# Group-normalised box ratio: mean from a projected column, sums behind each chunk, variance on the band matrices

**Profile.** The page is one execution under the profiler, slowest core; times in us unless marked ns, Lnnn a source line. Parts: engine busy times, 40 slices in busy tenths (PEclk is TensorE's granted clock), DMA queues, the critical chain, the costliest instruction groups (busy, mean ns, idle before and its releaser), DMA issues.

```text
span 324.0 us, 3866 instructions; the slowest of 8 cores (320.3 to 324.4 us)
## 1 busy us (share of the span) xinstructions
PE 253.3 (78%) x1214; PEld 133.3 (41%) x1214; DVE 247.3 (76%) x496; ACT 171.5 (53%) x261; POOL 88.2 (27%) x137
## 2 busy tenths in 40 slices
PE   0053508999999978979899999999996765999960
PEld 0043505545555544533354545555452322444520
DVE  1778486479898728846879998989898699999440
ACT  3441725344354244456436757675755958999430
POOL 3949291031230324300321310131021212224110
PEclk9999999999999999995999999999999987799995
DMA  7999330158998134581027857627650562578993
GB/s 179 295 330 242 107 89 27 51 196 175 219 255 263 55 120 159 173 261 43 18 61 170 204 95 211 113 56 118 215 89 18 96 99 35 77 125 129 126 149 89
DMA packets 26416, 44.79 MB, mean 138 GB/s; under 512 B 7258, under 2 KB 20920, under 8 KB 26397
## 3 DMA queue, kind: packets, MB, share of 16 engines
q1 hardware_dynamic: 21389, 33.49, 36.2%
q0 software_dynamic: 5008, 11.07, 21.9%
HBM read 13.43 MB, written 19.45 MB: 101 GB/s over the span
## 4 chain that ended last, share of the span: by engine, by line
PE 43%; DVE 30%; DMA 9%; ACT 7%; SPq 4%; issue 4%; DVEq 0%; ACTq 0%
PE ps_md L1380 26%; DMA stg<-in_xP 5%; DVE sums L1202 5%; PE ps_nums L1281 5%; PE ps_md L1281 4%; DVE hl L1202 3%; PE ps_nums L1349 2%; DVE ef L1053 2%; DVE sums L1179 2%; SPq L574 2%; DMA xin<-in_xP 2%; DVE xin L1239 2%; DVE st L1142 1%; PE ps_nums L1287 1%; ACT xq L883 1%
## 5 line engine op out<-in xcount | busy, mean ns | idle before, releaser
L1380 PE MATMUL ps_md<-hl,w 128*128 128x448 f16 (+1 forms) x378 | 80.5, 358 | 2.7 <-DVE w L1128 2.7
L1380 PE MATMUL ps_md<-sh,w 128*128 128x448 f16 (+3 forms) x294 | 64.1, 358 | 4.5 <-ACT x L873 4.5
L574 POOL DMA_DIRECT2D sh<-hl x84 | 40.4, 489 | 96.4 <-PE ps_md L1380 86.6
L873 ACT ACTIVATE x<-ps_md,yb 128x448 f32<-128x448 f32 x42 | 26.3, 633 | 54.1 <-PE ps_md L1380 45.7
L1380 PEld LDWEIGHTS ps_md<-hl,w 128*128 128x128 f16 x378 | 37.1, 99 | 39.6 <-DVE w L1128 4.1
L1380 PEld LDWEIGHTS ps_md<-sh,w 128*128 128x128 f16 (+1 forms) x294 | 28.5, 99 | 33.4 <-ACT x L873 5.5
L1142 DVE BATCH_NORM_STATS2 st<-x 128x6 f32<-128x464 f32 x42 | 26.2, 635 | 17.4 <-ACT x L873 17.4
L1281 PE MATMUL ps_md<-sums,cst 128*128 128x448 f32 x60 | 26.6, 541 | 0.9 <-DVE edge L1223 0.9
L1281 PE MATMUL ps_nums<-sums,cst 128*128 128x448 f32 x60 | 26.6, 540 | 0.6 <-DVE w L1239 0.6
L1202 DVE TENSOR_TENSOR_SCAN sums<-xq 128x464 f32<-128x464 f32 x24 | 25.2, 1107 | 0.0
L980 DVE BATCH_NORM_STATS2 st<-xin 128x6 f32<-128x448 f32 x27 | 15.0, 613 | 10.0 <-DMA xin<-in_xP 10.0
(11 more groups left out here) (187 smaller groups left out, 403.9 us busy)
## 6 DMA issues: line engine op xcount, KB each, us to landing
out_xP<-x SPq DMA_DIRECT2D x13, 703.5 KB, 5.6
xin<-in_xP SPq DMA_DIRECT2D x9, 672.0 KB, 6.7
sh<-hl SPq DMA_DIRECT2D x84, 56.0 KB, 2.6
out_xP<-w POOLq DMA_DIRECT2D x5, 703.5 KB, 7.8
out_xP<-xin POOLq DMA_DIRECT2D x4, 703.5 KB, 7.2
out_xP<-stg POOLq DMA_DIRECT2D x4, 703.5 KB, 7.3
sums<-in_xP SPq DMA_DIRECT2D x4, 672.0 KB, 13.5
hl<-stg SPq DMA_DIRECT2D x3, 672.0 KB, 8.0
```

Source lines behind the costliest of these rows:

```text
L574: eng.dma_start(sh[row:row + EACH, SLOT[c], parts, 2:2 + CPX], hl[place:P:SHIFT_PERIOD, tiles, src_parts, a:a + CPX]).then_inc(ready[SLOT[ ...
L873: nc.scalar.activation(x1_rows(n, c), pixels(ps_m[m % 2][:, a:a + CPX]), ACT.Identity, bias=yb[:, n:n + 1], scale=1.0 / WS).then_inc(s_me, 1)
L1380: last = nc.tensor.matmul(ps_m[m % 2][:, 0:CPX + e], w16[0:k_rows, i, f, wpart, n * P:(n + 1) * P], rhs, start=(t == 0), stop=(t == len(te ...
```

**Old kernel.**

| What | Value |
|---|---|
| Time, median of 3 | 327.92 us (326.77 to 328.05) |
| Profiled execution: span of its slowest core | 324.4 us |
| TensorE matmul busy | 253.3 us, 78% |
| VectorE busy | 247.3 us, 76% |
| ScalarE busy | 171.5 us, 53% |
| GpSimd busy | 88.2 us, 27% |
| Chain that ended last | PE 43%, DVE 30%, DMA 9%, ACT 7% |

**Computes.**

```python
# layer 0
x = x + conv_gate(_gn(x))      # shifted x @ w_h, x @ w_c, softmax gate from their mean, @ w_p
# layer 1
y = _gn(x)                     # 32 groups: (x - mean) / sqrt(var + eps), over pixels and 12 channels
s = box_sum(y, axis=W, 5)
num = box_sum(s * s, axis=C, 20)
d = box_sum(box_sum(y * y, axis=W, 5), axis=C, 20)
x = x + nan_to_num(num / (d * taps_per_pixel), nan=1.0)
```

**Modification.** The mean of x1 no longer comes from x1: a second extra column in front of the first chunk of the projection holds the (shifted) channel means of x, and gives the channel mean of x1. The pads of x1 get the group mean, so that centred squares and box sums need no variance. Three x1 buffers are used in a ring; box sums and square sums are kept in seven slots (five of their own, two in the weights' arena), and the ratio is written over the square sums. The variance comes from sums that ScalarE accumulates while it squares (for chunks 4 to 6 of image 0 in an extra pass, `stat`); its reciprocal scales the band matrices and, on ScalarE, the edge rows. The box part of image 0 now leaves one chunk, 6, behind the last projection instead of two.

```diff
-            "project:1.0 keep:1.0 read:2 project:1.1 keep:1.1 project:1.2 keep:1.2 window:0@1",
...
+            "project:0.0 keep:0.0 read:0 project:0.1 keep:0.1 read:1 project:0.2 keep:0.2 apart1 project:1.0 mean1 "
+            "read:2 pads:0 pads:1 pads:2 store:0 keep:1.0 z:0.0 window:0 project:1.1 z:0.1 keep:1.1 z:0.2 energy:0 ssq:0 "
+            "project:1.2 keep:1.2 store:1 read:3",
+        ) + tuple(
+            f"z:{c - 1}.0 window:{c - 1} project:{c}.0 z:{c - 1}.1 keep:{c}.0 z:{c - 1}.2 energy:{c - 1} project:{c}.1 "
+            f"keep:{c}.1 project:{c}.2 keep:{c}.2 ssq:{c - 1} store:{c} read:{c + 2}" for c in range(2, 4)) + (
...
+            f"z:{c + 6}.0 window:{c + 6} project:{c}.0 keep:{c}.0 z:{c + 6}.1 z:{c + 6}.2 tile:{c}.0 energy:{c + 6} "
+            f"project:{c}.1 keep:{c}.1 ssq:{c + 6} tile:{c}.1 escale:{c + 1} edge:{c + 1} project:{c}.2 keep:{c}.2 "
+            f"tile:{c}.2 edges:{c + 2} store:{c + 7}" for c in range(3, 6)) + (
...
+            "vsum:1 tile:6.0 tile:6.1 vprod:1 rs2:1 escale:7 tile:6.2 edge:7 window:13",
+        ) + tuple(f"edges:{d + 2} escale:{d + 1} dens:{d} logs:{d} nums:{d} edge:{d + 1} ratio:{d} " +
+                  {CHUNKS: "energy:13 ssq:13"}.get(d, "") for d in range(CHUNKS, 2 * CHUNKS))
...
+        def ring_free(eng, d):
+
+            if d >= RING:
+                eng.wait_ge(s_s, KT * (d - RING + 1))
+                eng.wait_ge(s_st[(d - RING) % CHUNKS], 16 * ((d - RING) // CHUNKS + 1))
...
-                    nc.vector.bn_stats(st1[:, n, c, :], x1[:, c, n, LEAD:ROW]).then_inc(s_st1, 1)
...
+                        nc.vector.tensor_scalar(cols1[:, n, :], ps_m[m % 2][:, 0:2], 1.0 / WS, None,
+                                                ALU.mult).then_inc(s_mc, 1)
...
+                    nc.scalar.activation(to, x1[:, c % RING, n, LEAD:ROW], ACT.Square,
+                                         bias=nb1[:, img, n:n + 1], scale=1.0, **total).then_inc(ready, 1)
...
+                elif what == "escale":
+
+                    b = c % len(edges_of)
+                    same = list(range(b, c + 1, len(edges_of)))
+                    act.wait_ge(s_rs, c // CHUNKS + 1)
+                    for by, copied in enumerate((s_e, s_ep)):
+                        wait(act, copied[b], 16 * sum(len(copied_by(d)[by]) for d in same))
+                    e = edges_in(c)[0:EDGE_N, :, :]
+                    nc.scalar.activation(e, e, ACT.Copy, scale=rs2[0:EDGE_N, c // CHUNKS, KT:KT + 1]).then_inc(s_es, 1)
...
+                    for kt in range(KT):
+                        ins = nc.vector.tensor_scalar(bands[c][:, kt, :], k("band32"), rs2[:, c, kt:kt + 1], None,
+                                                      ALU.mult)
+                    ins.then_inc(s_bd, 1)
```

More of the change, by code:

```diff
@@ L105, in constant_blob @@
     put("band32", box[0:P, 0:P])
-    rows, _ = edge_rows(C)
+    for m, members in enumerate(slabs + [3 * rest]):
+        for k in range(KT):
+            one = (c[k * P:(k + 1) * P, None] == np.array(members)[None, :])
+            if one.any():
+                put(f"place{k}{m}", np.pad(one.astype(np.float64), ((0, 0), (0, P - len(members)))), 1)
+    rows, _ = edge_rows(C)
+    of_row = np.zeros(P, int) - 1
+    for k, first, count, row in rows:
+        of_row[row:row + count] = k * P + first + np.arange(count)
+    for k in range(KT):
+        near = (of_row >= 0)[None, :] * (c[k * P:(k + 1) * P, None] // per == of_row[None, :] // per)
+        if near.any():
+            put(f"rows{k}0", near.astype(np.float64), 1)
     for m in range(KT):
@@ L237, in build @@
[L237 to L247, removed]
@@ L248, in build @@
-        image1_sums += [ratio_rows(stg_flat[:, 0:KT * SLAB])]
-        image1_sums += [hl[:, :, part, 0:2 * SLAB].bitcast(f32) for part in range(2)]
+        edge = sb("edge", [P, 2, 2, SLAB])
+        ONE = 2 * KT * SLAB
+        slots = [held[:, s, :, :, :] for s in range(FIXED)]
+        slots += [arena[:, s * ONE:(s + 1) * ONE].rearrange("p (q t n) -> p q t n", q=2, t=KT)
+                  for s in range(CHUNKS - FIXED)]
+        stg_flat = stg[:, :, :, :, :].rearrange("p s t k n -> p (s t k n)").bitcast(f32)
@@ new lines, in build @@
+        bands = [a.rearrange("p (t n) -> p t n", t=KT) for a in (
+            part_of_arena("r_hc")[:, 0:KT * P], arena[:, (CHUNKS - FIXED) * ONE:(CHUNKS - FIXED) * ONE + KT * P])]
+        xin_flat = xin[:, :, :, :].rearrange("p s t q -> p (s t q)")
+        GATED = KT * (NH + C)
+        unread = xin_flat[:, GATED:GATED + SLAB]
+        EDGE_AT = KT * ROW + 1
+        second_squares = xin_flat[:, 0:KT * ROW].rearrange("p (t n) -> p t n", t=KT)
+        edges_of = [edge[:, b, :, :] for b in range(2)]
@@ L308, in build @@
         fold_ps = [*ps_num, *ps_den]
[L311 to L343, removed]
+        def squares(d):
+            return second_squares if d > SQUARED and (d - SQUARED) % 2 else xq
+        def squares_before(d):
+            return max((e + 1 for e in range(d) if squares(e) is squares(d)), default=0)
+        def sums(d):
+            return slots[d % CHUNKS][:, 0, :, :]
@@ L345, in by_tile, with energies, edges_in, copied_by @@
+        def energies(d):
+            return slots[d % CHUNKS][:, 1, :, :]
+        def edges_in(d):
+            return edges_of[d % len(edges_of)]
+        def copied_by(d):
+            return (EDGES, ()) if d < CHUNKS else (EDGES[0::2], EDGES[1::2])
+        def lent(start, n, parts=P):
+            return held_flat[0:parts, 4 * NX + start:4 * NX + start + n]
         def by_tile(a):
             return a.rearrange("p (t n) -> p t n", t=KT)
-        wh_in, wp_in = (by_tile(lent(n, 0, KT * C)) for n in range(2))
@@ L349, in build @@
-        wr1 = by_tile(lent(0, 2 * KT * C, KT * CQ))
-        wr2 = lent(2, 0, KT * P * 3, CQ)
+        wh_in, wp_in = (by_tile(lent(n * KT * C, KT * C)) for n in range(2))
+        wr2 = lent(2 * KT * C, KT * P * 3, CQ)
+        wr1 = by_tile(lent(3 * KT * C, KT * CQ))
         def k(name, parts=P):
@@ L482, in build @@
         s_me = sem("x1_written")
-        s_st1 = sem("x1_stats_written")
         s_stc = sem("staged_copied")
[L485 to L488, removed]
+        s_x1p = sem("x1_pads_written")
+        s_s = sem("sums_written")
         s_q = sem("squares_written")
+        s_stat = sem("last_squares_summed")
         s_qw = sem("square_sums_written")
@@ L492, in build @@
         s_sq = sem("sums_squared")
-        s_e = [sem(f"edges_copied{b}") for b in range(2)]
-        s_ep = [sem(f"edges_copied_by_pool{b}") for b in range(2)]
+        s_e = [sem(f"edges_copied{b}") for b in range(3)]
+        s_ep = [sem(f"edges_copied_by_pool{b}") for b in range(3)]
+        s_es = sem("edges_scaled")
         s_el = sem("edges_low_written")
@@ L501, in build @@
         s_st = [sem(f"x1_stored{c}") for c in range(CHUNKS)]
-        s_acc = [sem(f"ratio_added{b}") for b in range(len(ratios))]
+        s_acc = [sem(f"ratio_added{b}") for b in range(CHUNKS)]
         s_out = sem("last_out_written")
@@ L523, in build @@
         )
         ROUND_BOTH = (
[3 rows of a table removed]
-        ) + tuple(
[L529 to L535, removed]
-        ROUND_LAST = (
-            f"moments1 tile:{LEFT}.0@1 norm1 tile:{LEFT}.1@1 square:0 edge:{END}@1 fix:0 tile:{LEFT}.2@1 energy:0 ssq:0 "
-            f"edges:0 tile:{END}.0@1 square:1 tile:{END}.1@1 fix:1 tile:{END}.2@1 window:{END} ssq:1 edge:0 energy:1 "
-            f"edges:1 square:2 fix:2 energy:2 ssq:2 edges:2 square:3 fix:3",
-        ) + tuple(f"dens:{c} nums:{c} logs:{c} energy:{c + 3} edge:{c + 1} ssq:{c + 3} edges:{c + 3} ratio:{c} "
-                  f"fix:{c + 4} square:{c + 4}" for c in range(CHUNKS))
@@ L542, in build @@
-        BY_CHUNK = ("square", "window", "fix", "ssq", "energy", "edges", "edge", "tile", "dens", "nums", "logs", "ratio")
[8 rows of a table added]
+        ) + tuple(
+            f"z:{c + 6}.0 window:{c + 6} project:{c}.0 keep:{c}.0 z:{c + 6}.1 z:{c + 6}.2 tile:{c}.0 energy:{c + 6} "
+            f"project:{c}.1 keep:{c}.1 ssq:{c + 6} tile:{c}.1 escale:{c + 1} edge:{c + 1} project:{c}.2 keep:{c}.2 "
+            f"tile:{c}.2 edges:{c + 2} store:{c + 7}" for c in range(3, 6)) + (
+            "z:12.0 window:12 project:6.0 keep:6.0 z:12.1 z:12.2 z:13.0 energy:12 project:6.1 keep:6.1 ssq:12 z:13.1 "
+            "project:6.2 keep:6.2 z:13.2 edges:8",)
@@ L612, in shifts, with copy_edges @@
                     shift(eng, i, d, moves, ready)
-        def copy_edges(eng, i, c, rows, copied):
-            done = CHUNKS * (i - 1) + c
-            if i == B:
-                eng.wait_ge(s_zero, 3 + 1 + 2)
-            wait(eng, s_el, done - 1)
-            eng.wait_ge(s_sq, done + 1)
-            eng.wait_ge(s_tap, done + 1)
+        def copy_edges(eng, d, rows, copied):
+            eng.wait_ge(s_zero, 3 if d < 2 else 4)
+            wait(eng, s_num, KT * (d - len(edges_of) + 1))
+            eng.wait_ge(s_sq, d + 1)
+            eng.wait_ge(s_tap, d + 1)
```

(155 more changed lines are left out.)

367 lines of the change are left out of this document (174 added, 193 removed), and 17 rows, old and new, of tables (ROUND_BOTH, ROUND_FIRST).

**Forecast.** The prediction took VectorE and a few serial steps to bound the tail, with TensorE setting the pace afterwards. From 328 us, less 25 (tail) and 4 (tile 0), plus 1.5 (first projection), it forecast 300 us, range 289 to 315 us.

**Outcome.** New time over old: 0.9657, so faster.

The changed kernel takes 316.63 us (315.11 to 317.12) against 327.5 us for the kernel before beside it: ratio 0.9657, 95% interval 0.9617 to 0.9697. That is faster, but 16.6 us above the forecast of 300 us and outside its range of 289 to 315 us.

What follows compares the result with a forecast made beforehand.

Steps and rivals of the forecast that it cites:

- What bounds the end: Tail: VectorE and a few serial steps set the time before; after the change TensorE's products set it, 5.76 us a chunk.
- The rest, about 32 us of the 84, is waiting: Tail, 234 to 318 us: about 32 us beyond nine chunks' products is waiting for statistics, squares, scans; 25 us saved.
- Tile 0 no longer waits: perhaps 4 more: First image's box products: tile 0 no longer waits for that image's statistics, saving perhaps 4 us more.
- 1 to 2 us: First image's projection: 24 scans instead of six, VectorE's load about 10 us a chunk, cost 1 to 2 us.
- The ring of three buffers as a way to a slower kernel: Both projections: each of 14 chunks waits 2.5 us for earlier scans, squares and stores; 35 us lost, about 335 us.

**Why the prediction was wrong in its size and right in its direction.**

**Main cause of the gain.** The second image's squares and sums stand ready when its variance arrives, so the products after the last projection run almost without a gap: 51.9 us for eight chunks, where the kernel before took 71.2 us for nine. At 5.76 us a chunk that leaves 5.8 us beyond the products instead of 19.4 us. TensorE's idle time in it is 3.1 us instead of 13.2 us; most of the rest of the difference is products that no longer run at a lower clock (mean 1.00 in the stage, 0.93 before). For a faster kernel this needs two things at once:

| Ratio to the kernel before (95% interval) | Statistics on VectorE | Statistics removed |
|---|---|---|
| Old order | 1 | 0.9904 (0.9878 to 0.9931), 36 of 42 removed |
| New order | 1.0131 (1.0079 to 1.0182) | 0.9657 (0.9617 to 0.9697) |

Removing statistics is worth 1.0% in the old order, 4.7 points in the new one; the new order alone loses 1.3%. The removed 26 us of VectorE are thus not the gain themselves; they are the room in which the scans can run early. The stages show it: the last stage follows the order (54.6 us with the statistics put back into the changed kernel, 69.5 us with most of them left out of the kernel before), and the projections pay for the load (with the statistics put back 5.0 and 8.6 us longer than in the changed kernel). Putting only the squares of the box sums back behind the variance made the kernel 321.46 us, ratio 0.9775, which gives back 1.2 of the 3.4 points; 2.2 of the 3.7 us by which its last stage grew are products at a lower clock, after a wait of 3.6 us that ScalarE's order made. That the scans' own place gives the rest was not isolated: the ring of three buffers doesn't let them wait.

**What bounds the end: right, at a slightly slower pace.** The prediction said that statistics, squares and scans that start only after the second image's variance hold the tail of the kernel before, and that products would set the pace in the changed one, at 5.76 us a chunk. The windows bear it out: in the kernel before VectorE was busy 23.36 of 25.2 us while two chunks of products were made; afterwards TensorE is busy for 48.81 of 51.9 us. The second image's seven chunks take 6.4 us each there (44.8 us from the first product to the last), so short waits remain.

**"The rest, about 32 us of the 84, is waiting": wrong, the largest miss.** The prediction took the stretch from 234 to 318 us of the kernel before, 84 us, subtracted nine chunks of box products (51.8 us) and called the rest waiting, of which 25 us would be saved. But a whole projected chunk, 9.1 us, still ran from 234 to 243 us, and the last 3.6 us came after the last product. The waiting was 84 - 51.8 - 9.1 - 3.6 = 19.5 us. This includes products that ran longer at a lower clock. Of it the change recovered 13.6 us, not 25. TensorE's busy time in that stretch, 67.2 us, stood beside the 51.8 us and could have shown the 9.1 us; the difference was put down to stretched products.

**"Tile 0 no longer waits: perhaps 4 more": wrong.** The prediction expected that the first image's box products would no longer be held up by its statistics. No run shows such a wait of 4 us: in the kernel before TensorE waits 0.6 us for these statistics between the folds, and none of its waits in the second projection is a box product's. From the end of the first projection to the end of the second, the kernel before took 110.1 us with five chunks of products and the changed one 117.0 us with six. Net of 5.8 us for the sixth that is 1.1 us lost instead of 4 gained. The first image's variance work now stands between the second folds: TensorE waits 3.18 us for its input and 2.46 us for the last folded weights (waits of TensorE in the changed kernel: total, times, longest):

```profile
PE ps_p L1325 <- DVE vp L1222: 3.2, 1, 3.2
PE ps_md L1450 <- DVE w L1179: 2.5, 1, 2.5
```

With the last fold moved ahead of the variance product the fold stage became 1.2 us shorter, but the first box product then waited 2.16 us for edge rows, and the kernel took 316.15 us.

**"1 to 2 us" for the fuller first projection: mis-sized.** It cost 4.2 us on the slowest cores, 2.5 us in the median of the eight. The prediction charged it to VectorE's load, about 10 us a chunk; measured were 62.07 us for seven chunks, 8.9 us each. The room it saw was read from 87 to 165 us, of which only the first 46 us belong to this projection. More load does lengthen this projection: by 5.0 us with the statistics put back. But with 12.9 us taken off VectorE it became only 2.0 us shorter, which is within the spread of the cores. The stall was not named: the last load is issued behind ten shift copies, lands late, ScalarE converts it ahead of a copy-out (its step that writes a projected chunk out as x1), and TensorE stands 4.04 us, where the longest stall of the kernel before is 2.55 us. Moving the conversion behind the copy-out only moved the wait, to 3.05 us at the product for the moments.

**The sum.** Forecast for tail, tile 0 and first projection: -25 - 4 + 1.5 = -27.5 us. The traces of the slowest cores show -13.6 + 1.1 + 4.2 = -8.3 us, and 2.0 us less at the start and the last stores, which weren't forecast. Two thirds of the miss (11.4 of 17.2 us) is the tail's misread slack.

**The ring of three buffers as a way to a slower kernel:** the prediction feared that each of 14 projected chunks would wait 2.5 us for scans and stores of an earlier one, 35 us in all. It didn't happen; in the second projection TensorE is busy for 100.87 of 103.9 us. What does make this order slower than the old one is VectorE's load: with the statistics put back it took 333.42 us.

**What to carry to other kernels.**

Before a stretch is called waiting, find the last instruction of every kind of work in it, and check the sum of the work against the engine's own busy time. Doing work earlier needs room on the engine that does it: look there first for what can go. Here neither step paid much alone: 1.0% gained by the one, 1.3% lost by the other. A small step set between the products that feed the next stage (here the variance between the folds) can leave the engine waiting, and one core can mislead: compare the stages of all cores before a difference of 1 or 2 us is given a cause.

**What was not expected of the hardware.**

After the 4.04 us stall of TensorE its next products ran at half the granted clock for about 6 us. Windows of the changed kernel:

```profile
100.00:106.00 6.00, 6.00 (x32) 2.92 (x30) 5.97 (x10) 3.67 (x5) 0.00 (x0) 1.00 0.86 253
106.00:110.00 4.00, 0.05 (x1) 0.00 (x0) 4.00 (x6) 3.14 (x7) 0.00 (x0) 0.90 0.43 167
110.00:116.00 6.00, 5.91 (x16) 2.41 (x17) 5.43 (x13) 1.22 (x4) 0.00 (x0) 0.50 0.00 0
116.00:120.00 4.00, 4.00 (x35) 2.23 (x34) 0.29 (x2) 2.98 (x5) 2.86 (x6) 1.00 0.22 65
```

Sixteen products took 5.91 us there at 0.50, the lower of the two levels, where sixteen take 3.05 us at full clock. So the stall cost this core about 7 us of TensorE's time, 4 of standing and 3 of slow products. On the other cores of this run the slow stretch at that place was as long on one, about half as long on five, and missing on one, after stalls of 2.9 to 4.2 us. The kernel before has a shorter stall, 2.55 us, with a slow stretch of its own in this projection.

A step of VectorE on four values, the scaling of the first image's variance, took 1078 ns; the same step for the second image took 170 ns. The first began while GpSimd was clearing a tile, and both ended at 152.7 us:

```profile
150.37 2.34 POOL L738 MEMSET xin<- 128x2688 f32 x1 [10.24 <-PE ps_nums L1419]
...
151.65 1.08 DVE L1228 TENSOR_SCALAR var<-var 128x4 f32<-128x4 f32 x1
```

The Trainium skill, "SBUF — State Buffer", section "Who interferes with whom", says that an operation of this kind on VectorE can need the ports that it shares with GpSimd, and that the later of the two then waits for the whole of the earlier one. By that rule the step ends with the clearing, and the trace agrees: 151.65 + 1.08 = 152.73 us against 150.37 + 2.34 = 152.71 us. So do the other cores: on five the clearing began first, and the step took 1.08 to 2.15 us and ended within 0.03 us of it; on two the step began first, about 0.14 us before the clearing, and took 170 ns. With the last fold moved ahead of the variance the two don't overlap on any core, and the step takes 170 ns on all. The step lies on the first image's variance path and is some 0.9 us longer on the core shown; what that cost the kernel is not shown.
